# A CIN tower on one core: one group of each layer gets its low part from an accumulating DMA, four groups whole instead of five, other ring sizes

**Profile.** How to read it: one execution, slowest core, us unless ns; L and a number is a source line. 1 busy time by engine, 2 the same in 40 slices (tenths; PEclk the granted TensorE clock), 3 DMA queues, 4 the chain that set the end, 5 groups by cost and what they waited for, 6 DMA issues and landing times.

```text
span 526.2 us, 5469 instructions
## 1 busy us (share of the span) xinstructions
PE 490.0 (93%) x1642; PEld 307.1 (58%) x1642; DVE 437.4 (83%) x405; ACT 273.5 (52%) x313; POOL 394.4 (75%) x260
## 2 busy tenths in 40 slices
PE   0568859999999999999999999999999999999997
PEld 0225535656565666667575657565666666574656
DVE  0374668999999999999999999999999999984650
ACT  2042346566565647474747565565647474734331
POOL 6889668788888889798889888888888474752440
PEclk9998969999999999999999999999999999999999
DMA  6668805546463717182735445463727080200000
GB/s 219 212 245 321 338 10 168 198 146 222 140 227 93 275 48 297 24 288 78 260 105 192 174 164 201 144 222 123 245 78 287 18 322 2 84 3 0 1 0 0
DMA packets 24054, 81.23 MB, mean 154 GB/s; under 512 B 4931, under 2 KB 16835, under 8 KB 19942
## 3 DMA queue, kind: packets, MB, share of 16 engines
q1 hardware_dynamic: 19942, 79.98, 42.0%
q0 software_dynamic: 4096, 1.06, 1.9%
HBM read 76.30 MB, written 4.72 MB: 154 GB/s over the span
## 4 chain that ended last, share of the span: by engine, by line
PE 87%; POOL 6%; DMA 3%; issue 2%; ACT 1%; DVE 0%; SPq 0%; DVEq 0%
PE y L704 16%; PE side L676 10%; PE side L704 10%; PE side L714 8%; PE side L716 8%; PE side L715 8%; PE y L714 7%; PE y L716 7%; PE y L715 7%; POOL emb L386 5%; PE side L680 2%; DMA x_still<-scratch 2%; PE side L777 2%; POOL low_S L396 1%; PE side L744 1%
## 5 line engine op out<-in xcount | busy, mean ns | idle before, releaser
L396 POOL TENSOR_TENSOR low_S<-rough,high_S 128x1024 fp32r<-128x1024 f32 x112 | 265.7, 2397 | 75.2 <-ACT high_S L587 75.0
L386 POOL DMA_INDIRECT emb<-in_tables,rows_sb x128 | 125.8, 983 | 36.8 <-issue 34.6
L587 ACT ACTIVATE high_S<-rough 128x1024 fp32r<-128x1024 f32 x112 | 118.5, 1058 | 52.7 <-DVE rough L474 51.6
L482 DVE TENSOR_TENSOR low_D<-rough_d,high_D 128x1024 fp32r<-128x1024 f32 x64 | 78.3, 1224 | 30.3 <-ACT high_D L587 29.8
L704 PE MATMUL y<-prod,wp_sb 128*128 128x512 f32 x200 | 94.1, 593 | 0.5 <-DVE prod L474 0.5
L474 DVE TENSOR_TENSOR rough<-x_rot,side 128x1024 f32<-128x1024 f32 x64 | 77.6, 1213 | 8.0 <-ACT side L556 8.0
L587 ACT ACTIVATE high_D<-rough_d 128x1024 fp32r<-128x1024 f32 x64 | 65.7, 1027 | 33.9 <-PE side L716 18.9
L714 PE MATMUL side<-high_S,w_high 128*128 128x512 f32 x120 | 59.5, 496 | 8.2 <-POOL low_S L396 8.2
L556 ACT ACTIVATE kept<-side,cb_sb 64x512 f32<-64x512 f32 x31 | 21.2, 683 | 86.8 <-PE side L716 86.4
L474 DVE TENSOR_TENSOR prod<-x_rot,h 128x1024 f32<-128x1024 f32 x48 | 58.4, 1216 | 1.8 <-PE side L704 1.8
L676 PE MATMUL side<-prod,w_sb 128*128 128x512 f32 x128 | 58.0, 594 | 1.6 <-DVE prod L454 1.6
(11 more groups left out here) (66 smaller groups left out, 651.5 us busy)
## 6 DMA issues: line engine op xcount, KB each, us to landing
x_rot<-scratch SPq DMA_DIRECT2D x15, 2560.0 KB, 9.1
x_rot<-scratch SPq DMA_DIRECT2D x15, 1536.0 KB, 6.2
x_still<-scratch SPq DMA_DIRECT2D x64, 64.0 KB, 3.5
scratch<-emb SPq DMA_DIRECT2D x16, 192.0 KB, 8.7
emb<-in_tables,rows_sb POOLq DMA_INDIRECT x128, 2.5
x_rot<-scratch SPq DMA_DIRECT2D x1, 2048.0 KB, 11.6
x_rot<-scratch SPq DMA_DIRECT2D x2, 768.0 KB, 6.2
x_rot<-in_w_split SPq DMA_DIRECT2D x1, 1408.0 KB, 8.7
```

Source lines behind the costliest of these rows:

```text
L386: nc.gpsimd.indirect_dma_start(out=emb[:, k, j, :], out_offset=None, in_=tables, in_offset=bass.IndirectOffsetOnAxis(ap=rows_sb[:, k, j:j ...
L396: nc.gpsimd.tensor_tensor(low["S"][:, at, :, :], rough[:, slot("rough S", k, layer, g), :, :], high["S"][:, at, :, :].bitcast(F32), ALU.su ...
L482: nc.vector.tensor_tensor(low["D"][:, at, :, :], rough_d[:, :, :], high["D"][:, at, :, :].bitcast(F32), ALU.subtract).then_inc(s_low["D"][ ...
L587: nc.scalar.activation(high[kind][:, slot(f"parts {kind}", k, layer, g), :, :], src, ACT.Copy).then_inc(s_high[layer], 1)
```

**Old kernel.**

| | before |
|---|---|
| median of 3 runs | 527.06 us (525.26 to 529.51) |
| the profiled execution | 528.16 us |
| span of that execution | 526.2 us |
| PE busy | 490.0 us (93%) |
| VectorE busy | 437.4 us (83%) |
| GpSimd busy | 394.4 us (75%) |
| ScalarE busy | 273.5 us (52%) |
| DMA, hardware queue | 79.98 MB, 42.0% of the span on 16 engines |

**Reference program.**

```python
def _cin_forward(x, Ws, bs):
    x0 = x; h = x; xs = []
    for i in range(3):
        z = (x0[:, :, None, :] * h[:, None, :, :]).reshape(B, F * G, E)
        y = relu(einsum('oc,bce->boe', Ws[i], z) + bs[i][None, :, None])
        if i != 2:
            x_keep, h = y[:, :64], y[:, 64:]
        else:
            x_keep, h = y, y
        xs.append(x_keep)
    return sum(concatenate(xs, axis=1), axis=2)
h = concatenate([z, dense_ctx], axis=1)
h = maximum(h @ W_top1 + b_top1, 0.0)
h = maximum(h @ W_top2 + b_top2, 0.0)
y = h @ W_top3
```

**Patch.**

- Layer 0's group 5 goes from kind S to a new kind A; layer 1's group 4 goes from P to A. Four groups (not five) stay whole, and 12 (not 11) are split.
- For an A group ScalarE writes the high part, and then once more the high part with the sign turned, to `low_A`. GpSimd then issues a DMA that adds the product (`rough`, 128 rows of 4 KB) to `low_A`, and TensorE waits for that DMA. An addition on one partition stands ahead of the DMA.
- `USE` of layer 1 is another order. The P ring has 2 buffers (3 before), the rough ring 8 (7), the ring of high parts 6 (7); ScalarE now waits for a free buffer for every kind of group. In step 0 the first layer of chunk 1 stands one group later in TensorE's order.
- The scratch memory of the dynamic DMAs is 4096 (8192 before).

```diff
-KINDS = ["SPSDSSDP", "SPDSPSDP"]
+KINDS = ["SPSDSADP", "SPDSASDP"]
-USE = [[1, 0, 3, 2, 4, 7, 5, 6], [1, 2, 0, 4, 3, 7, 6, 5]]
+USE = [[1, 0, 3, 2, 4, 7, 5, 6], [1, 2, 0, 3, 7, 4, 6, 5]]
...
 TAKEN = {"P": OF["P"][:KINDS[0].count("P")] + [(-1, g) for g in range(T0 // GT)] + OF["P"][KINDS[0].count("P"):],
-         "S": OF["S"], "D": OF["D"]}
-RING = {"P": 3,
-        "rough S": 7,
+         "S": [x for x in ALL if x in OF["S"] + OF["A"]], "D": OF["D"]}
+RING = {"P": 2,
+        "rough S": 8,
         "rough D": 1,
-        "parts S": 7,
+        "parts S": 6,
         "parts D": 1}
...
+        low_a = sb("low_A", [P, 2, GT, C], F32R)
...
             def take_low(c, k, layer, g):
 
-                at = slot("parts S", k, layer, g)
-
+                at = low_at(k, layer, g)
+                if kind_of(layer, g) == "A":
+
+                    pool.wait_ge(s_neg[layer], c + 1)
+                    nc.gpsimd.tensor_tensor(held[:, layer:layer + 1], base_sb[0:1, 0:1], base_sb[0:1, 0:1], ALU.add)
+                    nc.gpsimd.dma_start(low_a[:, layer, :, :], rough[:, at, :, :],
+                                        accum_op=ALU.add).then_inc(s_lowA[layer], 16)
+                    return
...
             def round_high(s, k, edge, layer, g):
...
-                if last and kind == "D":
+                if last:
 
                     act.wait_ge(s_used[last[1]], used(*last))
 
                 act.wait_ge(s_made[layer], made(s - layer, layer, g))
...
+                if kind == "A":
+                    if edge is None or s - layer > 0:
+                        act.wait_ge(s_used[layer], used(s - layer - 1, layer, g))
+                    nc.scalar.activation(low_a[:, layer, :, :], src, ACT.Copy, scale=-1.0).then_inc(s_neg[layer], 1)
...
+                        if kind == "A":
+                            pe.wait_ge(s_lowA[l], 16 * (c + 1))
+                        else:
+                            pe.wait_ge(s_low[kind][l], low_done(c, l, g))
...
-            L0_WITHIN = 5
+            L0_WITHIN = 6
...
-    nc = bacc.Bacc("TRN2", target_bir_lowering=False, num_devices=1, dynamic_dma_scratch_size=8192)
+    nc = bacc.Bacc("TRN2", target_bir_lowering=False, num_devices=1, dynamic_dma_scratch_size=4096)
```

More of the change, by code:

```diff
@@ L64 @@
 NG0 = T0 // GT + 1
-KINDS = ["SPSDSSDP", "SPDSPSDP"]
-USE = [[1, 0, 3, 2, 4, 7, 5, 6], [1, 2, 0, 4, 3, 7, 6, 5]]
+KINDS = ["SPSDSADP", "SPDSASDP"]
+USE = [[1, 0, 3, 2, 4, 7, 5, 6], [1, 2, 0, 3, 7, 4, 6, 5]]
 ALL = [(layer, g) for layer in range(2) for g in range(NG)]
-OF = {kind: [x for x in ALL if KINDS[x[0]][x[1]] == kind] for kind in "PSD"}
+OF = {kind: [x for x in ALL if KINDS[x[0]][x[1]] == kind] for kind in "PSDA"}
 SPLIT = [x for x in ALL if x not in OF["P"]]
 TAKEN = {"P": OF["P"][:KINDS[0].count("P")] + [(-1, g) for g in range(T0 // GT)] + OF["P"][KINDS[0].count("P"):],
-         "S": OF["S"], "D": OF["D"]}
-RING = {"P": 3,
-        "rough S": 7,
+         "S": [x for x in ALL if x in OF["S"] + OF["A"]], "D": OF["D"]}
+RING = {"P": 2,
+        "rough S": 8,
         "rough D": 1,
-        "parts S": 7,
+        "parts S": 6,
         "parts D": 1}
@@ L87 @@
 assert (STEPS - 8) % SLOTS == 0
-assert RING["rough S"] == RING["parts S"]
+assert [KINDS[layer].count("A") for layer in range(2)] == [1, 1]
 PART = 6
@@ L103, in kind_of, with ring_of, low_at @@
     return KINDS[layer][g]
+def ring_of(kind):
+    return "S" if kind == "A" else kind
+def low_at(k, layer, g):
+    return slot("rough S", k, layer, g)
 def slot(buf, k, layer, g):
@@ L164, in dlrm_tower @@
         rows_sb = sb("rows_sb", [P, SLOTS, JC], I32)
+        held = sb("held", [1, 2], I32)
         emb = sb("emb", [P, SLOTS, JC, E])
@@ L169, in dlrm_tower @@
         rough = sb("rough", [P, RING["rough S"], GT, C])
-        low_s = nc.alloc_sbuf_tensor_at("low_S", [P, RING["parts S"], GT, C], F32R,
+        low_s = nc.alloc_sbuf_tensor_at("low_S", [P, RING["rough S"], GT, C], F32R,
                                         offset=nc.sbuf_base - 4 * RING["rough S"] * GT * C)
@@ L230, in dlrm_tower @@
         s_low = {kind: [sem(f"s_low{kind}{n}") for n in (1, 2)] for kind in "SD"}
+        s_neg = [sem("s_neg1"), sem("s_neg2")]
+        s_lowA = [sem("s_lowA1"), sem("s_lowA2")]
         s_used = {-1: sem("s_used0"), 0: sem("s_used1"), 1: sem("s_used2")}
@@ L391, in take_low @@
             def take_low(c, k, layer, g):
-                at = slot("parts S", k, layer, g)
+                at = low_at(k, layer, g)
[5 more added lines that the diff above has]
+                    return
                 pool.wait_ge(s_high[layer], high_done(c, layer, g))
-                nc.gpsimd.tensor_tensor(low["S"][:, at, :, :], rough[:, slot("rough S", k, layer, g), :, :],
-                                        high["S"][:, at, :, :].bitcast(F32), ALU.subtract).then_inc(s_low["S"][layer], 1)
+                nc.gpsimd.tensor_tensor(low["S"][:, at, :, :], rough[:, at, :, :],
+                                        high["S"][:, slot("parts S", k, layer, g), :, :].bitcast(F32),
+                                        ALU.subtract).then_inc(s_low["S"][layer], 1)
             def step(s, i, k, edge):
@@ L404, in step @@
                 if edge != LAST_STEP:
-                    s_groups = [g for l, g in OF["S"] if l == 0]
+                    s_groups = [g for l, g in TAKEN["S"] if l == 0]
                     for g in s_groups:
@@ L413, in step @@
                 if edge != 0:
-                    for g in [g for l, g in OF["S"] if l == 1]:
+                    for g in [g for l, g in TAKEN["S"] if l == 1]:
                         take_low(s - 1, k, 1, g)
@@ L464, in make @@
                 kind = kind_of(layer, g)
-                buf = {"P": "P", "S": "rough S", "D": "rough D"}[kind]
-                dst = {"P": prod, "S": rough}[kind][:, slot(buf, k, layer, g), :, :] if kind != "D" else rough_d[:, :, :]
+                buf = {"P": "P", "S": "rough S", "A": "rough S", "D": "rough D"}[kind]
+                dst = {"P": prod, "S": rough, "A": rough}[kind][:, slot(buf, k, layer, g), :, :] if kind != "D" else rough_d[:, :, :]
                 last = last_user(buf, s, k, edge, layer, g)
-                if last and kind in "PS":
+                if last and kind in "PSA":
                     dve.wait_ge(s_used[last[1]], used(*last))
@@ L577, in round_high @@
             def round_high(s, k, edge, layer, g):
-                kind = kind_of(layer, g)
-                last = last_user(f"parts {kind}", s, k, edge, layer, g)
-                if last and kind == "D":
+                kind, ring = kind_of(layer, g), ring_of(kind_of(layer, g))
+                last = last_user(f"parts {ring}", s, k, edge, layer, g)
+                if last:
                     act.wait_ge(s_used[last[1]], used(*last))
                 act.wait_ge(s_made[layer], made(s - layer, layer, g))
-                src = rough[:, slot("rough S", k, layer, g), :, :] if kind == "S" else rough_d[:, :, :]
-                nc.scalar.activation(high[kind][:, slot(f"parts {kind}", k, layer, g), :, :], src,
+                src = rough[:, slot("rough S", k, layer, g), :, :] if ring == "S" else rough_d[:, :, :]
+                nc.scalar.activation(high[ring][:, slot(f"parts {ring}", k, layer, g), :, :], src,
                                      ACT.Copy).then_inc(s_high[layer], 1)
+                if kind == "A":
+                    if edge is None or s - layer > 0:
+                        act.wait_ge(s_used[layer], used(s - layer - 1, layer, g))
+                    nc.scalar.activation(low_a[:, layer, :, :], src, ACT.Copy, scale=-1.0).then_inc(s_neg[layer], 1)
             def bring_near(c, i, k):
@@ L707, in layer @@
                     else:
-                        n_split, at = SPLIT.index((l, g)), slot(f"parts {kind}", k, l, g)
-                        pe.wait_ge(s_low[kind][l], low_done(c, l, g))
+                        n_split, at = SPLIT.index((l, g)), slot(f"parts {ring_of(kind)}", k, l, g)
+                        if kind == "A":
+                            pe.wait_ge(s_lowA[l], 16 * (c + 1))
+                        else:
+                            pe.wait_ge(s_low[kind][l], low_done(c, l, g))
                         for t in range(GT):
                             w_hi, w_lo = w_high[:, n_split, t, :], w_low[:, n_split, t, :]
-                            hi, lo = high[kind][:, at, t, :], low[kind][:, at, t, :]
+                            hi = high[ring_of(kind)][:, at, t, :]
+                            lo = {"S": low["S"][:, low_at(k, l, g), t, :] if kind == "S" else None,
+                                  "D": low["D"][:, 0, t, :], "A": low_a[:, l, t, :]}[kind]
                             nc.tensor.matmul(total, w_hi, hi, start=start and t == 0, stop=False)
```

**After the run.** Slower: a run takes 37.5% more time than it did.

| | before | after |
|---|---|---|
| median | 526.86 us (4 runs, 525.26 to 529.51) | 724.75 us (4 runs, 723.39 to 726.83) |
| ratio after to before | | 1.3755, 95% interval 1.3702 to 1.3807 |
| the profiled execution | 528.16 us | 723.39 us |
| span | 526.2 us | 721.6 us |
| mean granted clock of TensorE | 0.986 | 0.893 |

The change makes the kernel 198 us slower. Ratios are of runs in the chip's faster state alone; one run of the last experiment (695.5 us) was in the slower one.

A forecast was written before the change was run, and what follows sets the result against it. TensorE was taken to bound the steady part at 28.05 us a step. Saved matmuls gave 521.5 us, the P ring of two made it 538, and late A groups, taken at 31 us, gave 558 us, range 522 to 590.

The forecast's parts named there:

- TensorE bounds the kernel before: Steady part: TensorE busy in all of 360 us, VectorE with only 4% to spare; a step takes 28.05 us.
- a split group is 0.35 us cheaper than a whole one: Layer 1's group 4: about 1.35 us instead of 1.72, giving back 5.5 us in 16 steps, 521.5 us if nothing waits.
- The ring of two makes TensorE wait 1.0 us a step for group 2: Layer 1: group 2's low part comes late, TensorE waits some 1.0 us, the step is 0.7 us longer: 538 us.
- Layer 0's DMA lies on a loop: Layer 0's group 5, late through DMA: loop 29.6 to 31.6 us, plus 1.5 to 3.5 us a step; 31 us taken.
- The landing of 3 to 5 us: Accumulating DMA of 512 KB: landing taken between 64 KB at 3.5 us and 1536 KB at 6.2 us.
- The strongest way to the other side: VectorE's lead is more elastic, the DMA lands within its cover, only saved matmuls are left: 521.5 us; faster by over 1% 0.14.

The follow-up runs named there:

- the last experiment: The changed kernel, whole, with the P ring at three and the ring of high parts at four instead of six: 686.94 us (four runs), ratio 1.3006.

**Why the prediction was wrong.**

The prediction said 558 us (522 to 590), slower with a chance of 0.74. The kernel took 724.75 us: the direction was right and so was the kind of loop, but the DMA that decides was not in the sum, and a DMA's landing was mis-sized.

**The main cause.** In each step TensorE waits about 10 us for the DMA that makes the low part of the last layer's A group: 10.4 us in the step from 306.06 us, of the 13.7 us that it grew (28.05 to 41.8 us), and 1.3 us more go to matmuls at half the granted clock behind the wait. (Layer 0 is the CIN's first large layer, `layer` 0 in the code, the last layer is `layer` 1; each has one A group and one such DMA.) Three things make up that wait. First, the DMA: without the last layer's DMA the kernel took 612.44 us, without both 552.04 us, and without both and with a P ring of three 529.86 us, so that all else in the change comes to 1%. Second, its company: SyncE issues the 2560 KB load of `x_rot` 0.5 us after it, and it lands 12.4 us after its issue; with the load cut to 256 KB it lands in 6.0 us and the kernel took 645.5 us. Third, the DMA is issued only 2.1 us ahead of TensorE's need, and an earlier issue would need an earlier product, which lies on the same closed loop.

**The loop.** With a P ring of two, VectorE may write group 1 of the last layer only when TensorE has used the first near product. From the changed kernel's trace: that product starts at 296.17; the A group's DMA is issued at 305.56 (9.4 us); TensorE goes on at 318.04 (12.5 us); it finishes the last layer at 323.64 (5.6), layer 0 at 336.06 (12.4), and frees the near product for the next start at 337.98 (1.9): 41.8 us. All of the DMA's landing is in that sum, none of it is hidden. The step less the landing is therefore nearly constant while the landing changes. On average over ten steps, from one issue of the DMA to the next: 42.08 less 12.15 is 29.9 us; with the small load 35.78 less 5.98 is 29.8; with the load in smaller packets 37.50 less 7.49 is 30.0.

**Step by step.**

- *TensorE bounds the kernel before, a step is 28.05 us, and a split group is 0.35 us cheaper than a whole one.* Right as prices: the changed trace has the same 1.72 and 1.38 us. But that they come back as time was not shown: with both DMAs left out and the P ring at three, the kernel took 529.86 us and not 521.5, 1% more than before. Its step of 28.38 us has TensorE waiting for GpSimd's low parts, 0.5 us at a time (4.7 us in 360), and VectorE 95% busy (340.69 of 360 us). A floor for TensorE was taken for the time. What else keeps the step from 27.7 us was not separated.
- *The ring of two makes TensorE wait 1.0 us a step for group 2, 538 us in all.* Mechanism right, size near: the changed kernel's waits have exactly 1.0 us, 14 times (1.2 us by the gap between the matmuls). The whole cost of the ring is 22 us (552.04 against 529.86 us with both DMAs left out), 1.4 us a step; the prediction had 16.5 us.
- *Layer 0's DMA lies on a loop from VectorE's group 1 of the last layer to TensorE's next use of the near product, of 29.6 to 31.6 us.* That loop exists, and binds where that DMA is the only one: without the last layer's DMA the step was 34.1 us. By terms: products 20.3 us (predicted 18.7), two ScalarE passes 2.0 (2.1), issue 0.6 (1.3, for which the prediction had no row), landing 4.7 (3 to 5), TensorE 6.4 (4.5). TensorE's term was too small because eight of its twelve matmuls right behind the wait ran at half the clock (0.50 granted from 318 to 320 us), which the prediction had left out.
- *What failed: only layer 0's DMA was put into the sum.* The last layer's A group has its own DMA on the same loop, used sixth in its layer and not seventh, and the prediction never asked when that one is issued and what else is issued then. The timeline of the kernel before could have told: VectorE makes group 4 of that layer at 225.52 us, and SyncE issues the 2560 KB load at 230.29, when group 7 is made.

```profile
225.52 1.22 DVE L474 TENSOR_TENSOR prod<-x_rot,h 128x1024 f32<-128x1024 f32 x1
...
230.29 0.35 SPq L310 DMA_DIRECT2D x_rot<-scratch  x1
```

The product, two ScalarE passes and the issue, by the prediction's own terms 1.2, 2.1 and 1.3 us, put the DMA at an estimated 230.1 us, right beside the load. In the changed kernel it is this DMA that decides, and layer 0's costs 0.6 us a step. Even a landing of 4.6 us would not have saved the forecast: with the 29.9 us that the step has besides the landing, an estimate is a step of 34.5 us, 6.5 us over the 28.05 before, and over 16 steps some 630 us in all.
- *The landing of 3 to 5 us*, taken from the sizes of other DMAs, held for layer 0's DMA, which has no load beside it (4.6 to 4.7 us), and was wrong by a factor of about three for the last layer's (12.4 us). Packets of the load (20480 B, 0.78 us) and of the accumulating DMA (4096 B, 0.33 us) alternate: 15 to 16 of the one and 16 of the other in each microsecond from 309.5 to 313.5 us, on 16 engines. With the same bytes in packets of 4096 B, issued as five loads up to 3.9 us behind the DMA, it landed in 7.65 us and the kernel took 668.85 us. By the Trainium skill, "DMA: Bandwidth & Descriptors", section "Queues, rings and completion order", an engine goes round the queues packet by packet; the counts of this trace, about one for one, agree.
- *The strongest way to the other side, that VectorE's lead is elastic and covers the DMA*, is refuted by the same loop: with 12.4 us of landing after a lead of 2.1 us, TensorE waited 10.4 us, and none of the landing was hidden in the step.

**What the small ring isn't.** It is not what keeps the DMA exposed by itself. With the P ring back at three, both DMAs there and the ring of high parts at four, the kernel took 686.94 us: 38 us less, but the step was still 39.5 us. By the waits a second tie stood right behind the first: the one buffer of the D groups, which the last layer frees only behind the A group (ScalarE's wait for it was 137.2 us in all). The changed kernel's own page has it already, at 134.5 us. I expected 615 to 665 us from freeing the first tie, so that reasoning was wrong too. Whether another order of that layer's groups would open the second one was not tried.

**Left open.** The last layer's DMA mostly moves its first packet 3 to 5 us after its issue, layer 0's 1.46 us after. The load was issued 0.5 us behind the first, and GpSimd subtracts right behind it; with the load cut down it was still 2.7 to 3.0 us as a rule. What of that is GpSimd's doing was not separated. The late start is worth little beside the load: in two steps the first packet came 1.46 us after the issue, and the DMA still landed in 11.7 and 12.0 us. The shares of the causes also don't add up singly, since they lie on one loop: taking out the load gives back 79 us, the last layer's DMA 112 us, the ring 38 us.

**What to carry to other kernels.**

A DMA that stands in for an engine's work has to be priced by when it is issued against when it is needed, and beside the transfers that are issued at that moment, in every place where the change puts it; a median over all of them hid 12 us behind 5. Ask which buffer ties the producer to the consumer: if the DMA lies inside that loop, its whole latency is added to every step, and opening one tie only shows the next. A small DMA that is waited for can suffer from the packet size of the large one beside it, so look at the packets and not at the bytes alone.

**What the runs showed of the hardware.**

- Two DMAs on the same engines took turns by packets and not by bytes: 15 to 16 packets of 20480 B and 16 of 4096 B a microsecond on 16 engines (309.5 to 313.5 us of the changed kernel), and 48 of the small ones alone.
- An accumulating DMA of 512 KB from SBUF to SBUF landed in 4.6 us with no load beside it; its 4 KB packets took 0.33 us each.
- After about 10 us without matmuls the granted clock was at 0.50, and the next matmuls took 0.43 us each from start to start and not 0.23. Behind the wait of 3.7 us with the small load it was 0.57 in the three microseconds from 315.78, and without the last layer's DMA, behind a wait of 2.3 us that ended at 316.46, it was 0.50 from 318 to 320 us.
